# Routed experts on TensorE: whole byte addresses in registers, advanced per chunk by fused register adds

**Profile.** The page is one execution under the profiler, slowest core; times in us unless marked ns, Lnnn a source line. Parts: engine busy times, 40 slices in busy tenths (PEclk is TensorE's granted clock), DMA queues, the critical chain, the costliest instruction groups (busy, mean ns, idle before and its releaser), DMA issues.

```text
span 2757.3 us, 52361 instructions; the slowest of 8 cores (2729.6 to 2757.3 us)
## 1 busy us (share of the span) xinstructions
PE 2617.8 (95%) x16663; PEld 1555.7 (56%) x16814; DVE 727.9 (26%) x1472; ACT 534.1 (19%) x899; POOL 486.4 (18%) x762
## 2 busy tenths in 40 slices
PE   5999889899999999999799999999999799999998
PEld 2444334344554444444577777777777577776443
DVE  2542657564443211111001101111100000000765
ACT  0010444443443000000011111111111011110211
POOL 1000445340001011111211212111121121110100
PEclk8999999999999999999999999999999899999999
DMA  8979989487777757659999999999998999999763
GB/s 148 174 119 110 136 136 123 99 175 204 206 212 144 139 130 153 145 131 131 189 197 197 196 199 198 192 184 193 193 187 278 228 197 202 201 205 211 249 183 122
DMA packets 153963, 483.61 MB, mean 175 GB/s; under 512 B 17056, under 2 KB 70688, under 8 KB 144800
## 3 DMA queue, kind: packets, MB, share of 16 engines
q0 software_dynamic: 78080, 346.63, 71.0%
q1 hardware_dynamic: 75648, 133.63, 15.5%
HBM read 670.77 MB, written 135.56 MB: 292 GB/s over the span
## 4 chain that ended last, share of the span: by engine, by line
PE 83%; DMA 12%; SPq 2%; issue 1%; ACT 1%; DVE 1%; POOL 0%; ACTq 0%; DVEq 0%; POOLq 0%
PE pb L621 35%; PE pb L537 15%; PE pb L479 7%; PE pb L682 7%; PE pb L436 5%; PE pb L370 4%; DMA o_s<-ost 4%; PE pb L372 4%; SPq L1418 2%; DMA hT<-he_s 2%; DMA dw<-sd 2%; DMA xw<-xw 1%; DMA y_s<-yst 1%; PE pbh L602 1%; DMA ch<-pc_s 1%
## 5 line engine op out<-in xcount | busy, mean ns | idle before, releaser
L621 PE MATMUL pb<-ch,xsT 128*128 x5888 | 757.7, 271 | 18.6 <-DMA ch<-eg 11.7
L621 PEld LDWEIGHTS pb<-ch,xsT 128*128 128x128 bf16 x5888 | 563.5, 96 | 198.6 <-issue 42.4
L537 PE MATMUL pb<-x1T,sgw 128*128 128x512 bf16 x1999 | 446.0, 379 | 3.3 <-DVE pre L808 0.7
L621 PE MATMUL pb<-ch,hT 128*128 x2944 | 375.6, 273 | 29.4 <-DMA hT<-he_s 19.8
L621 PEld LDWEIGHTS pb<-ch,hT 128*128 128x128 bf16 x2944 | 285.6, 97 | 118.9 <-issue 39.2
L537 PEld LDWEIGHTS pb<-x1T,sgw 128*128 128x128 bf16 x2048 | 198.1, 98 | 230.4 <-issue 0.9
L955 DVE TENSOR_TENSOR hb<-sge,pb 128x256 bf16<-128x256 f32 x192 | 76.9, 410 | 717.4 <-ACT sge L1107 710.1
L436 PE MATMUL pb<-xT,wq 128*128 128x512 bf16 x1002 | 238.4, 389 | 1.7 <-issue 0.2
L479 PE MATMUL pb<-wo,o_t 128*128 128x512 bf16 x963 | 219.4, 379 | 6.4 <-DMA wo<-wo 3.2
L1283 POOL DMA_DIRECT2D ch<-eg x192 | 101.6, 530 | 608.8 <-PE pb L621 553.6
L682 PE MATMUL pb<-dw,hsb 128*128 128x512 bf16 x878 | 192.6, 379 | 0.9
(11 more groups left out here) (145 smaller groups left out, 2058.7 us busy)
## 6 DMA issues: line engine op xcount, KB each, us to landing
ch<-eg POOLq DMA_DIRECT2D x192, 512.0 KB, 22.2
ch<-pc_s POOLq DMA_DIRECT2D x118, 512.0 KB, 22.4
ch<-ed POOLq DMA_DIRECT2D x74, 512.0 KB, 18.2
pc_s<-eg POOLq DMA_DIRECT2D x64, 512.0 KB, 14.3
pc_s<-ed POOLq DMA_DIRECT2D x54, 512.0 KB
xres<-xt SPq DMA_DIRECT2D x16, 1024.0 KB, 7.8
out<-outb SPq DMA_DIRECT2D x16, 1024.0 KB, 5.8
y_s<-yst SPq DMA_DIRECT2D x88, 128.0 KB, 17.8
```

Source lines behind the costliest of these rows:

```text
L537: m = t.matmul(pb[2 * r + m2][:, :], sgw[(2 * f + m2) % 6][:, dc * 128:(dc + 1) * 128], x1T[tb][:, dc * 512:(dc + 1) * 512], start=dc == 0 ...
L621: m = t.matmul(pb[i // 2][:, o:o + 256], lhs(w, k), ch[c % 24][:, bass.ds(offs[w], 256)], start=k == 0 and i % 2 == 0, stop=k == 15, skip_ ...
```

**Timings so far.**

| | us |
|---|---|
| median of 3 runs | 2749.17 |
| lowest, highest of the runs | 2747.63, 2994.32 |
| span of the profiled execution (slowest core) | 2757.3 |
| spans of the eight cores in it | 2729.6 to 2757.3 |
| TensorE busy | 2617.8 (95%) |
| TensorE weight loads | 1555.7 (56%) |
| VectorE, ScalarE, GpSimd busy | 727.9, 534.1, 486.4 |
| matmuls of line 621 (routed experts), both phases | 757.7 + 375.6 |
| first and last start of line 621 | 1325.2, 2521.4 |

**Task.**

```python
logits = x @ router_w
expert_idx = jnp.argmax(logits, axis=-1)
score = jax.nn.sigmoid(jnp.max(logits, axis=-1))
xs = x * score[:, None]
for e in range(n_experts):
    m = (expert_idx == e)[:, None]
    xe = jnp.where(m, xs, 0.0)
    h = jax.nn.silu(xe @ gate_w[e]) * (xe @ up_w[e])
    out = out + jnp.where(m, h @ down_w[e], 0.0)
shared = jax.nn.silu(x @ shared_gate_w) * (x @ shared_up_w) @ shared_down_w
return (out + shared)
```

**Change tried.** The registers of TensorE used to hold an expert's column offset; ahead of every matmul one register add made the byte address in the chunk tile from it. Now register w holds the whole byte address of group w's columns in the current chunk, and it is moved on in place when the chunk changes: one fused instruction adds the same constant to up to six registers. A half needs two of them per chunk; in the last two chunks of a half, where pairs of groups are finished one after another, one per pair, and two more at the end of the half. The branch and the code block around every slice are gone as well. The registers now have fixed numbers from 20 on, and VectorE makes the offsets in bytes (512 instead of 256 per expert).

```diff
--- before.py
+++ after.py
@@ -1,5 +1,6 @@
 import contextlib
 import itertools
+import struct
 import numpy as np
 import ml_dtypes
 import concourse.bass as bass
@@ -28,6 +29,7 @@
 NPC = len(PCL)
 K = 1024
 SB0 = 16512
+ADR0 = 20
 
 
 def _lam():
@@ -348,6 +350,22 @@
         n = 512 if g < 5 else 384
         return hT[g][:, fc * n + (w % 4) * 128:fc * n + (w % 4) * 128 + 128]
 
+
+    fused = itertools.count(4000000)
+
+    def fused_add(t, regs, delta):
+
+        n = len(regs)
+        word = [251, 16] + [0] * 10 + [2 ** n - 1, 4 * n]
+        for _, number in regs:
+            word += [1, 8, number, number] + list(struct.pack("<i", delta))
+        acc = [mybir.RegisterAccess(regref=r.name, dtype=I32) for r, _ in regs]
+        t.add_instruction(mybir.InstFusedRegOps(
+            name=f"I-{next(fused)}", engine=mybir.EngineType.PE, isa_opcode=251, op_name="FusedRegOps",
+            verify=False, instr=word + [0] * (64 - len(word)), ins=acc, outs=acc,
+            regops=[mybir.InstRegisterAlu(
+                name=f"I-{next(fused)}", engine=mybir.EngineType.PE, op=ALU.add, is_64bit=False,
+                ins=[x, mybir.ImmediateValue(dtype=I32, value=delta)], outs=[x]) for x in acc]))
 
     def pe_prog(t):
         def kv_tile(i):
@@ -579,18 +597,23 @@
 
 
         t.wait_ge(dv_srt, SRT_END)
-        regs = [t.alloc_register(f"ew{w}") for w in range(NW)]
-        t.load(regs, woff[0:1, 0:NW])
-
-        offs = []
-        for w in range(NW):
-            offs.append(t.snap(regs[w], min_val=0, max_val=(NE - 1) * 256))
-            t.free_register(regs[w])
-            t.to_reg(offs[w] * 2)
-        for w in range(NW):
-            t.free_register(t.to_reg(offs[w]))
-
-
+        adr = [t.alloc_register(f"adr{w}", reg_id=ADR0 + w) for w in range(NW)]
+        t.load(adr, woff[0:1, 0:NW])
+
+        def cols(w, c):
+
+            base = SB0 + choff[c % 24] * K
+            at_ = bass.RuntimeValue.of_register_unchecked(
+                adr[w], min_val=base, max_val=base + (NE - 1) * 512,
+                guaranteed_mod_val=0, out_of_modulus=128)
+            return bass.AP(ch[c % 24], (at_ - base) // 2, [[2048, 128], [1, 256]])
+
+        def advance(ws, delta):
+
+            for i in range(0, len(ws), 6):
+                fused_add(t, [(adr[w], ADR0 + w) for w in ws[i:i + 6]], delta)
+
+        advance(range(NW), SB0 + choff[0] * K)
 
         def htrans(gq):
 
@@ -606,6 +629,11 @@
         def half(j, p, lhs):
 
             ws = range(12) if p == 0 else range(12, NW)
+            def step(c, upto):
+
+                if upto < 384:
+                    advance(ws, (choff[upto % 24] - choff[c % 24]) * K)
+
             def mm(k, i):
                 c, w = 16 * j + k, ws[i]
                 if p == 0 and i == 0:
@@ -619,10 +647,9 @@
                         t.wait_ge(ac_y, 12 * (j - 16) + 6 * p - 6 + i // 2 + 1)
                 o = (i % 2) * 256
                 m = t.matmul(pb[i // 2][:, o:o + 256], lhs(w, k),
-                             ch[c % 24][:, bass.ds(offs[w], 256)],
+                             cols(w, c),
                              start=k == 0 and i % 2 == 0, stop=k == 15,
                              skip_group_check=True)
-                t.free_register(t.to_reg(offs[w] * 2 + (SB0 + choff[c % 24] * K)))
                 if p == 1 and w == NW - 1:
                     m.then_inc(pe_ch, 1)
                 elif k == 15 and i % 2 == 1:
@@ -631,30 +658,31 @@
             for k in range(14):
                 for i in range(len(ws)):
                     mm(k, i)
+                step(16 * j + k, 16 * j + k + 1)
                 if j < 16 or (j == 16 and p == 0):
                     gq = NG * j + 3 * p - 3 + k // 2 - 1
                     if k in (2, 4, 6) and gq >= 0:
                         htrans(gq)
 
             for i0 in range(0, len(ws), 2):
-                for k in range(14, 16):
-                    for i in range(i0, min(i0 + 2, len(ws))):
-                        mm(k, i)
+                two = ws[i0:i0 + 2]
+                for i in range(i0, i0 + len(two)):
+                    mm(14, i)
+                advance(two, (choff[(16 * j + 15) % 24] - choff[(16 * j + 14) % 24]) * K)
+                for i in range(i0, i0 + len(two)):
+                    mm(15, i)
+            step(16 * j + 15, 16 * j + 16)
 
         t.wait_ge(dv_gt, 2 * NW)
         for j in range(24):
-            t.br(f"slice{j}")
-            with nc.body(f"slice{j}", valid_engines=[mybir.EngineType.PE]):
-                if j == 16:
-                    t.wait_ge(s_hl[0], 48)
-                    t.wait_ge(ac_ht, 16 * NG - 3)
-                half(j, 0, xs_ap if j < 16 else hT_ap)
-                if j == 16:
-                    t.wait_ge(s_hl[1], 48)
-                    t.wait_ge(ac_ht, 16 * NG)
-                half(j, 1, xs_ap if j < 16 else hT_ap)
-                t.br(f"slice{j}_end")
-            nc.switch_bb(f"slice{j}_end")
+            if j == 16:
+                t.wait_ge(s_hl[0], 48)
+                t.wait_ge(ac_ht, 16 * NG - 3)
+            half(j, 0, xs_ap if j < 16 else hT_ap)
+            if j == 16:
+                t.wait_ge(s_hl[1], 48)
+                t.wait_ge(ac_ht, 16 * NG)
+            half(j, 1, xs_ap if j < 16 else hT_ap)
 
 
         t.wait_ge(ac_y, 12 * 8)
@@ -936,7 +964,7 @@
                 v.tensor_reduce(ewn[:, 0:NW], ap(cmp_, 368, 0, [[8, NW], [1, 8]]), AX.X,
                                 ALU.add).then_inc(dv_srt, 1)
                 v.wait_ge(dv_srt, 46)
-                v.tensor_scalar(woff[:, 0:NW], ewn[:, 0:NW], 7.0, 256.0, ALU.min,
+                v.tensor_scalar(woff[:, 0:NW], ewn[:, 0:NW], 7.0, 512.0, ALU.min,
                                 ALU.mult).then_inc(dv_srt, 1)
             hmul(u)
             if f >= 3:
```

**Estimate beforehand.** TensorE was taken to set the routed stage's pace, with chunk transfers as the new limit after the change: of 168 us, 90 would come through, 2749 - 90 = about 2660 us, range 2595 to 2740 us.

**Effect.** Run time went down by 0.82%.

| | before | after |
|---|---|---|
| median of all eight runs, us | 2750.8 | 2725.1 |
| median of the runs compared, us | 2748.5 | 2724.4 |
| span of the profiled execution, us | 2757.3 | 2719.2 |
| gate and up slices (16), first to last start, mean of the 8 cores | 786.4 | 756.6 |
| down slices (8), the same | 403.4 | 397.4 |

The ratio of after to before is 0.9918, 95% interval 0.9900 to 0.9935: 0.8% faster, 24 us where 90 had been forecast. The two profiled executions differ by 38 us, somewhat more than the medians. The stage rows are worked out from the first and last starts of the expert products on each core.

A forecast was written before the change was run, and what follows sets the result against it.

The forecast's parts named there:

- the register add ahead of every product cost some 19 ns: Routed stage: an expert product takes 128 ns, about 109 needed; 8832 x 19 ns = 168 us would go if TensorE alone counted.
- The sign: TensorE's transposes with constant addresses follow each other in 65 ns, so the 19 ns were read as the sequencer's.
- the fused adds are hidden: Routed stage: 1728 fused adds, at 32 ns per add, are 5 ns per product, hidden by the sequencer's slack.
- the strongest way to a slower end: Fused adds hold up matmuls, 200 ns exposed each: 2927 us; chance of slower by over 2%: 0.10.
- chunk transfers would be the new limit: Routed stage: DMA share already 0.99 to 1.04 through most of it, so TensorE would come to wait for chunks.
- TensorE could first run 45 us ahead in each of the two phases: Routed stage: chunks asked for about 70 us ahead land in 25.4 us, so 90 us of the 168 is gained.
- 98 to 99.8% busy outside the two entries: Routed stage before the change: TensorE sets the pace, with waits for chunks of only some 13 us.
- the clock stays at 1.00: TensorE's granted clock was expected to stay at 1.00 after the change.

**Why the prediction missed the size, and what held the kernel.**

**The main cause.** The change made TensorE's products faster, and the transfers that feed them could not follow. In the routed stage of the changed kernel the DMA share was 1.03 to 1.04 in every 100 us from 1400 to 2000 us, the engines moved only 4% more bytes than before (198 against 190 GB/s written in 1700 to 2000 us), and TensorE's waits for chunks went from 13 to 58 us and for result stores, through ScalarE, from 8.5 to 32.7 us. With every chunk copied from a bf16 version in place of mostly cast from float32, which leaves out reading most of the expert weights and takes the load off the DMA engines (share 0.5 to 0.7), the same change was worth 131 us (2720.5 to 2589.6 us) in place of 24 (2748.5 to 2724.4 us). Between the changed kernel with its real chunks and with copied ones, the products' idle time is 94 us apart (119.3 against 25.6) and their busy time 36 us, which together is the 128 us that the stages differ by, within 2 us.

**That the register add ahead of every product cost some 19 ns: right in kind, too large.** With transfers out of the way the product pitch went from (753.7 + 375.0) us / 8832 = 127.8 ns to (672.2 + 331.0) us / 8832 = 113.6 ns. That is 14.2 ns, 125 us in all, against 131 us between the two runs. As the products still take their address from a register, the add is what went; what the other 5 of the 19 ns are was not tested. The forecast took half of a 512-column product, 109 ns, as the floor, and so had 168 us. The sign was drawn from the right comparison: transposes with constant addresses, which need a weight load and a matmul each and no add, followed each other in 65 ns.

**That the fused adds are hidden: right within 12 us.** With all chunks copied and all fused adds doubled, 1728 more, the kernel took 2601.6 us against 2589.6. So the strongest way to a slower end, 200 ns exposed for each, was far off. Putting the branches and code blocks around the slices back gave 2589.8 us against 2589.6: they cost nothing.

**That chunk transfers would be the new limit: right. That TensorE could first run 45 us ahead in each of the two phases, 90 us in all: wrong. This is the step that failed.** It took a chunk to be asked for 23 chunks ahead, about 70 us. But a slice is done in two halves over the same 16 chunks, and a chunk's buffer is freed only in the second. So chunk k, for k of 8 or more, is asked for when chunk k - 8 has been used in the second half of the slice before, and is needed in the next first half. For k = 12 that is 11 chunks of 11 products and 12 of 12, 265 products: 34 us at 128 ns. The median landing of 22.6 us left 11 us of slack, not 45 (25.4 us in one stretch left less). After the change 265 products are 30 us at 113.6 ns, and the median landing is 32.5 us: no slack is left. The trace shows the waits just there, near the end of first halves: a slice's last chunk was asked for at 1507.39 us, and TensorE could go on with it at 1540.78 us.

A reserve like this can only be spent once. What counts over 24 slices is the rate. A gate and up slice took 49.2 us before (786.4 / 16), 47.3 after and 42.5 with all chunks copied. If the changed kernel's pace is the transfers' own, a slice needs 47.3 us, 96% of the 49.2 that the old kernel gave it: a room of 1.9 us a slice, 30 us in the phase. The bytes give the same without that assumption: 190 GB/s at a share of 0.99 before and 198 at 1.04 after, in 1700 to 2000 us, are 4% of 786.4 us, some 31. The rows that said so stood in the forecast itself, a DMA share of 0.99 in one stretch of the old kernel and 1.04 in others, and they were given less weight than the landing time.

The down slices gained less still: 403.4 to 397.4 us. The forecast had the old kernel's TensorE 98 to 99.8% busy outside the two entries, but in 2400 to 2500 us it was 92.7% busy, and in the down slices it waited 8.5 us for result stores. It put no term for these stores; after the change the wait was 32.7 us.

**How much the DMA engines had left.** The tile sizes give the bytes of a gate and up slice: 12 casts read 1.049 MB each, 4 copies 0.524 MB, and 0.75 MB of results is stored in HBM, together 15.4 MB. What follows are estimates from these sizes and the measured time of a slice. That is 314 GB/s of HBM traffic before and 326 after; with 6 of 16 chunks copied it is 14.4 MB in 44.9 us, 321 GB/s; with all copied 9.1 MB in 42.5 us, 215 GB/s. The two changed kernels that the transfers bound, those with 4 and with 6 copies, end near the same figure, so the casts look like the load. Whether HBM sets it or the DMA engines' work on a cast is open: a cast reads twice the bytes of a copy, so the runs cannot tell the two apart. The Trainium skill, HBM Reference, Specifications (TRN2), states an effective share of about 358 GB/s for a core whose neighbour streams too; the 321 to 326 estimated here come to about 90% of it, and no run here shows what HBM alone would allow.

**That the clock stays at 1.00: wrong, but a consequence.** The stretches from 1400 to 2000 us had 0.97 to 0.98, and 2200 to 2300 us had 0.91, with stops of 9.4 and 7.2 us for result stores in it. With all chunks copied it was 1.00 again in those stretches. The page of the changed kernel has 1039.0 us for the products, against 1003.2 with all chunks copied. So the products were busy 36 us longer for the same work; with the same instructions and a lower granted clock, this is read as the part of them that ran at the lower of the two levels, 1.2 GHz, and it went when the waits went. The Trainium skill, TensorE: Matmul & The Clock Gate, What's actually happening, tells of the same two levels, 1.2 and 2.4 GHz, and that idleness leads to the lower one; the trace agrees, with 0.91 in the stretch that holds the two long stops.

**With more chunks copied.** With 6 of 16 chunks copied in place of 4 the gate and up phase took 718.0 us, with 8 copied 693.8, with all 680.5, against 756.6. Behind 1400 us, TensorE of the slowest core waited for chunks 41.5 us in that phase with 4 copied, 16.5 with 6 and not at all with 8. Only at 8 did the DMA share fall below 1.03 there. The totals (ratios to the kernel before of 0.977 and 0.960) gained less than an account by rate had expected, since the down phase has its own load: with 4 of its 74 casts gone it stayed at 396.5 us, with 18 gone it fell to 371.8.

**What to carry to other kernels.**

When a stage shows one engine at 99% and the DMA share at 1.0 as well, price a faster engine by the bytes that it will ask for per microsecond, not by how long before its use a transfer now lands. Read that lead from the order in which buffers are freed: with two passes over the same tiles half of the chunks get only half of the lead that the buffer count promises, here 34 us instead of some 68 (23 chunks of 23 products at 128 ns). To find what a change is worth by itself, relieve the other limit in both kernels and compare those two; here that gave 131 us where the plain comparison gave 24. The next step for this kernel would be fewer float32 reads in the routed stage.

**What the runs showed of the hardware that was not expected.**

- One fused register instruction adds to up to six TensorE registers that later matmuls use as addresses; 1728 more of them cost about 12 us, 7 ns each.
- An add of 32 ns ahead of each 256-column product cost 14 ns of pitch, 127.8 against 113.6 ns.
- Transfers at the same written bytes, all copied in place of three quarters cast from float32, took the DMA share from 1.03 to 0.61 (198 and 197 GB/s written) in the kernel before, and the median landing from 22.6 to 8.8 us.
- Adding up prices of single transfers was too good: 32 casts turned into copies gave 38.6 us, where 3.2 us for a cast (worked out from the changed kernel's slice) and 1.59 for a copy (from a run with copies alone) had made it 51.
